# A graph layer's edge loop, written out in full instead of looped over registers

### What is the reference?

```python
xn = _layernorm(x, axis=-1)
qkv = (xn @ W_qkv + b_qkv).reshape(N, H, 3 * DH)          # H = 8, DH = 32
q, k, v = (qkv[..., :DH], qkv[..., DH:2 * DH], qkv[..., 2 * DH:])
scores = einsum('ehd,ehd->eh', k[src], q[dst]) * COEF
smax = segment_max(scores, dst, num_segments=N)
ex = exp(scores - smax[dst])
denom = segment_sum(ex, dst, num_segments=N)
probs = ex / maximum(denom[dst], 1e-20)
message = segment_sum(v[src] * probs[:, :, None], dst, num_segments=N)
out = concatenate([x, message], axis=1) @ W_out + b_out
```

### Which lines change?

The loop over ten laps is replaced by constants: every engine's body is written out for all 116 turns. Each call gets `At(None, first)`, so all waits compare with constants and all tile and table addresses that came from the lap register are constants. The 32 table words of a lap are still loaded. `TIMES` is 116, `BODY` 8, `LAPS` 10. The bank of `rescale` comes, for the later chunks, from the third packed word rather than from the first two; its shift is a constant.

```diff
         def over(eng, body):
-            for first in range(2 * BODY):
-                body(At(None, first))
-            with eng.Fori(0, LAPS) as i:
-                for first in range(2 * BODY, 3 * BODY):
-                    body(At(i, first))
-            for first in range((LAPS + 2) * BODY, TIMES):
+            for first in range(TIMES):
                 body(At(None, first))
```

### Where does the old version spend its time?

The page is one execution under the profiler, slowest core; times in us unless marked ns, Lnnn a source line. Parts: engine busy times, 40 slices in busy tenths (PEclk is TensorE's granted clock), DMA queues, the critical chain, the costliest instruction groups (busy, mean ns, idle before and its releaser), DMA issues. The chain is left out here.

```text
span 1260.6 us, 24341 instructions
## 1 busy us (share of the span) xinstructions
PE 1015.3 (81%) x5857; PEld 738.9 (59%) x5858; DVE 778.8 (62%) x1479; ACT 463.5 (37%) x1147; POOL 595.4 (47%) x639
## 2 busy tenths in 40 slices
PE   4979578887978889798888898887898408999996
PEld 3756445555655555555555565554687407778885
DVE  4535246866767668676686776875344305777775
ACT  1312112433434334343343343434211105666563
POOL 4422376757566566575565756760222160322232
PEclk9998888989989899898898998998896558999998
DMA  6352676657567575665665756650335132443430
GB/s 219 138 124 101 221 239 185 195 179 203 160 183 204 170 204 171 181 197 168 186 193 173 202 171 180 208 168 7 118 93 179 25 101 79 104 123 117 134 77 2
DMA packets 90804, 191.71 MB, mean 152 GB/s; under 512 B 18100, under 2 KB 46393, under 8 KB 90750
## 3 DMA queue, kind: packets, MB, share of 16 engines
q0 software_dynamic: 41200, 120.02, 34.1%
q1 hardware_dynamic: 47268, 68.63, 16.8%
q10 hardware_dynamic: 2282, 2.37, 0.6%
HBM read 166.08 MB, written 28.66 MB: 154 GB/s over the span
## 5 line engine op out<-in xcount | busy, mean ns | idle before, releaser
L873 POOL DMA_INDIRECT kv<-kv_tab,index x440 | 442.5, 1006 | 260.4 <-issue 125.2
L1210 PE MATMUL ps_acc<-weighted,hot 128*128 128x264 f32 x880 | 321.1, 469 | 32.2 <-DVE weighted L1032 29.0
L948 ACT ACTIVATE accq<-ps_acc x441 | 171.8, 390 | 373.0 <-PE ps_acc L1210 308.9
L1158 PE MATMUL ps_q<-accq,hotT 128*128 x1320 | 190.6, 282 | 29.6 <-DVE run_b L1140 16.4
L1210 PEld LDWEIGHTS ps_acc<-weighted,hot 128*128 128x128 f32 x880 | 144.5, 206 | 84.3 <-issue 60.8
L1158 PEld LDWEIGHTS ps_q<-accq,hotT 128*128 128x128 bf16 x1320 | 125.3, 97 | 83.7 <-issue 40.5
L1096 DVE TENSOR_TENSOR prod<-kv,ps_q 128x1024 f32<-128x1024 f32 x110 | 133.8, 1216 | 49.2 <-PE ps_q L1158 46.2
L1032 DVE TENSOR_TENSOR weighted<-kv,probs 128x1024 f32<-128x1024 f32 x110 | 133.5, 1215 | 4.1 <-PE ps_acc L1210 4.1
L1104 DVE TENSOR_REDUCE scores<-prod 128x32 f32<-128x1024 f32 x110 | 133.6, 1214 | 3.1 <-issue 0.2
L1623 POOL DMA_INDIRECT out_dram<-yb,token x32 | 50.5, 1580 | 170.2 <-DVE yb L1817 168.8
L1214 PEld LDWEIGHTS ps_acc<-ident 128*128 128x128 bf16 x440 | 45.5, 103 | 94.3 <-issue 66.6
(11 more groups left out here) (297 smaller groups left out, 1615.5 us busy)
## 6 DMA issues: line engine op xcount, KB each, us to landing
w_raw<-in_L_ffn_w_dram SPq DMA_DIRECT2D x16, 1024.0 KB, 5.5
rel_wide<-rel_rows SPq DMA_DIRECT2D x28, 512.0 KB, 4.9
kv<-kv_tab,index POOLq DMA_INDIRECT x440, 3.7
xnT_rows<-xnT_now SPq DMA_DIRECT2D x25, 256.0 KB, 2.3
kv_tab<-kv SPq DMA_DIRECT2D x25, 256.0 KB, 2.1
xT<-xnT_rows SPq DMA_DIRECT2D x25, 256.0 KB, 2.7
x_buf<-kv SPq DMA_DIRECT2D x8, 520.0 KB, 7.2
xb<-x_buf SPq DMA_DIRECT2D x8, 520.0 KB, 4.7
```

The costliest lines, as they stand in the source:

```text
L873: pool.indirect_dma_start(kv[:, BS * g % RING + m, :], None, kv_tab, bass.IndirectOffsetOnAxis(ap=index[:, g // BC % 2, column:column + 1] ...
L948: act.activation(t["acc"][:, tile, :], ps_acc[:, bank, 0:W], ACT.Copy).then_inc(flushed, 1)
L1158: last = pe.matmul(ps_q[:, m, :], hotT[:, g % BODY, m * P:(m + 1) * P], t["q3"][:, bass.ds((steps[m] >> 4) + part * D, D)], start=(part == ...
L1210: pe.matmul(ps_acc[:, bass.ds(bank, 1), 0:W], hot[:, g % 2, m * P:(m + 1) * P], weighted[:, g % 2, m, :], start=False, stop=True, skip_gro ...
```

### What were the times without the change?

| what | before |
|---|---|
| median of 3 runs | 1262.74 us (1259.89 to 1262.88) |
| the profiled execution: its own time, its span | 1262.29 us, 1260.6 us |
| instructions executed | 24341 |
| TensorE busy (matmul) | 1015.3 us, 81% of the span |
| VectorE busy | 778.8 us, 62% |
| GpSimd busy | 595.4 us, 47% |
| ScalarE busy | 463.5 us, 37% |
| matmuls L1210, L1158 (edge stage) | 321.1 us in 880, 190.6 us in 1320 |
| granted TensorE clock, mean | 0.903 of full speed |
| DMA, mean | 152 GB/s |

### Did it help?

The edit saved 1.6% of the run time.

| | before | after |
|---|---|---|
| median, 6 runs each | 1262.65 us (1259.89 to 1267.37) | 1241.55 us (1239.37 to 1248.39) |
| ratio | | 0.9835, 95% interval 0.981 to 0.9859 |
| the profiled execution: own time, span | 1262.29 us, 1260.6 us | 1248.39 us, 1246.6 us |
| instructions executed | 24341 | 22984 |
| TensorE busy | 1015.3 us, 81% | 1004.6 us, 81% |

The kernel is faster by 21.1 us.

The account below looks back on a forecast made before the run. TensorE, busy 43 of 51 us a lap, was taken to bound the laps, with the opening hole on the path. Ten laps falling from 513.7 to 490.3 us save 23, giving 1239.5 us, range 1234 to 1248.

Parts of the forecast that it names:

- taking the laps outside the loop as the price: Edge stage: ten looped laps, 513.7 us, become like the two straight ones, mean 49.0, so 490.3, 23 us less.
- the hole at the start of a lap lies on the path: Lap start, before the scores' transpose: TensorE waits only for its own instructions, while VectorE and ScalarE wait for it.
- 0.66 us of the hole is the turn of the loop: Lap start: hole 3.65 us in the loop, 2.99 straight; only 0.66 is the turn, the table load stays.
- issue within a lap and the clock make up the rest: Within laps: waits need no computed register, so issue is faster; clock granted 0.96 and 0.94 straight, 0.93 in the loop.
- nothing is added, and the longer code fetches unnoticed: Whole kernel: gathers, matmuls and vector work stay the same; code to fetch grows from only 29 and 25 packets.
- The rival: Each lap: fetches queue behind gathers, opening another 2.99 us hole; 30 us back, kernel 1269 us; chance of slower 0.07.

### Why was the prediction right, and where one term was mis-sized?

**The main cause.** TensorE's own stream of instructions. (A lap is eight batches of the edge stage, about 51 us; ten laps were the loop. The hole is the idle stretch of TensorE that opens each lap.) In the looped form the stream has 49 register additions a lap more, nearly all of them between the matmuls, since waits compare with counts computed from the lap register. With only TensorE written out the ten laps fell from 513.7 to 495.1 us, of 491.8 in the changed kernel, and the kernel took 1246.83 us; with everything but TensorE written out they stayed at 512.8, the kernel at 1260.94. With all code written out but TensorE's counts and addresses still taken from a register, they took 510.4 and the kernel 1261.72 us. So the registers are worth 18.5 us of the 21.9 and the turn of the loop about 2.4; the four other engines bring 1.0 us by themselves and 3.3 on top of TensorE's shorter stream. And 48 instructions a lap that compute nothing, put where the additions had been, gave 511.2 us and a kernel of 1266.48 (the kernel before took 1264.43 on the same chip): each takes a place in the stream.

**The method, taking the laps outside the loop as the price: right.** The prediction took the two laps that were already straight, 48.64 and 49.41 us, as what every lap would become, and summed ten of them to 490.3 us. They took 491.8. The predicted time was 1239.5 us with a saving of 23; the measured one is 1241.55, a saving of 21.1, inside the range of 1234 to 1248. That it came so near is in part luck of the sample. The laps that are written out fall into two kinds, about 48.7 and 49.9 us; six of the ten were of the shorter kind, and of the two reference laps one was (48.64) while the other lay between (49.41). With ten laps of one kind the sum would have been 487 or 499 us.

**That the hole at the start of a lap lies on the path: right.** Five instructions that compute nothing, added at the start of each lap, made each hole 0.75 us longer; nine such holes, 6.8 us, came back as 8.2 us of lap time.

**That 0.66 us of the hole is the turn of the loop: mis-sized.** The hole did fall from 3.65 to 3.02 us. But in the trace the turn lasts 0.49 us (an addition, the branch, a register instruction, up to the start of the table load), and about 0.10 us is one more register instruction between the two halves of the load, which the loop needs for the address. And with the lap still counted in a register but no branch the hole was 3.37: without the branch alone it is 0.28 us shorter.
**That issue within a lap and the clock make up the rest: right, the clock less evenly than thought.** The prediction expected all laps to be like the straight ones, at a granted clock of 0.94 to 0.96. Four of the ten came out at 0.93 to 0.94 with 49.6 to 50.1 us, six at 0.96 with 48.6 to 49.1; before, all ten were at 0.93 or 0.94. The mean difference between the two kinds, 1.15 us, times six laps that moved to the higher clock is 6.9 us of the 21.9. The four that stayed at the lower clock are still 1.5 us shorter than a lap of the loop (49.9 for 51.4), which makes the other 15.0 us over ten. That is a reading of the laps, not an isolated cost: in the run with 48 added instructions a lap the clock was 0.97 and the laps were as long as the loop's. How much the clock alone gave stays open.

**That nothing is added, and the longer code fetches unnoticed: right.** The rival was a stream that runs dry once a lap, 30 us. The packets of instructions went from 29 and 25 to 57 and 47; no lap has a second idle stretch of TensorE above 0.94 us, and the one it has is shorter. The Trainium skill, in "Runtime: NRT & Kernel Launch", section Instruction fetch mechanics, says that a long kernel is streamed in blocks, with the next fetched while one is executed, and the cost mostly hidden; the trace agrees, with 3.02 us of hole in the written-out laps beside 2.99 in those that were straight before.

### What carries over to other kernels?

Where an engine's instructions are short and many, count the instructions in its queue, not only the busy ones: some fifty register or semaphore instructions in a lap of 50 us, none of which is counted as busy time, cost 3.6% of the lap on the engine that sets the pace. Shortening the streams of the four others alone brought nothing measurable; once TensorE's was short, it brought another 3.3 us in the laps. When a loop is to be written out, look first at which engine's stream matters; here TensorE alone brings 18.6 of 21.9 us, and the turn of the loop is the small part of what goes, 2.4 us. The best forecast for a changed form is a stretch of the same kernel that already has it.

### What did the runs show of the hardware that was not expected?

A register addition on TensorE's queue is recorded with 36 ns, but the next instruction of the queue starts 92 to 97 ns after most of them; the recorded length is not the price in the stream. Increments of a semaphore are recorded with 51 ns, and five of them made the hole 0.75 us longer, 150 ns each. Where 48 such increments a lap stood between the matmuls, 474 in the ten laps, they lengthened the laps by (511.2 - 491.8) / 474 = 41 ns each, and the rest of their 150 ns did not show. The granted clock doesn't follow the length of the hole: with a hole of 3.8 us it was 0.94 over the ten laps, with one of 3.65 us 0.93, with one of 3.0 us 0.95 in the changed kernel and 0.97 in the one with added increments between the matmuls.
